# A unit's row maxima finished seven steps ahead of its first score in place of five, in a two-layer attention and mixture-of-experts kernel

## What was changed

One number is changed. The item at step t becomes (t + 7) % 16, on TensorE and VectorE alike. The last item of the next unit is in step 8 and no longer in step 10; two more items of unit 1 are computed ahead of unit 0, and unit 14 has two steps fewer with maxima.

```diff
 EPS = 1e-5
-LEAD = 5
+LEAD = 7
```

## The program it belongs to

```python
q = (x @ Wq + bq).reshape(Bn, Nn, H, d)      # Nn = 2048, H = 16, d = 16
k = (x @ Wk + bk).reshape(Bn, Nn, H, d)
v = (x @ Wv + bv).reshape(Bn, Nn, H, d)
scores = jnp.einsum('bnhd,bmhd->bnmh', q, k) / math.sqrt(d)
att = jax.nn.softmax(scores, axis=2)
attval = jnp.einsum('bnmh,bmhd->bnhd', att, v).reshape(Bn, Nn, Dn)
return attval + x
```

## The kernel as it stood

| | us |
|---|---|
| median of the runs (3 runs, 1091.69 to 1094.83) | 1092.51 |
| the profiled execution | 1092.85 |
| its span, first to last instruction | 1091.0 |
| PE busy | 944.5 |
| DVE busy | 856.0 |
| ACT busy | 674.9 |
| POOL busy | 296.8 |
| mean granted TensorE clock, share of full speed | 0.916 |

### Its profile

The page is one execution under the profiler, slowest core; times in us unless marked ns, Lnnn a source line. Parts: engine busy times, 40 slices in busy tenths (PEclk is TensorE's granted clock), DMA queues, the critical chain, the costliest instruction groups (busy, mean ns, idle before and its releaser), DMA issues.

```text
span 1091.0 us, 22102 instructions
## 1 busy us (share of the span) xinstructions
PE 944.5 (87%) x7744; PEld 426.7 (39%) x7744; DVE 856.0 (78%) x1204; ACT 674.9 (62%) x1300; POOL 296.8 (27%) x351
## 2 busy tenths in 40 slices
PE   4887989899899989999899898995969989797766
PEld 3442223223222222222232232222347778696545
DVE  6589979889889999899898898892537755746665
ACT  0222879779788888798797797794744334354112
POOL 2052894001000221100100010074435720314453
PEclk9999889989899998899998898898888989898888
DMA  7470000023110101001101001120001253343221
GB/s 174 120 127 30 18 9 6 13 70 110 30 27 9 30 12 25 28 6 33 28 6 33 28 6 31 37 34 2 6 6 55 81 160 99 92 135 108 59 67 58
DMA packets 90477, 54.81 MB, mean 50 GB/s; under 512 B 49334, under 2 KB 86038, under 8 KB 90390
## 3 DMA queue, kind: packets, MB, share of 16 engines
q1 hardware_dynamic: 82806, 43.52, 16.1%
q0 software_dynamic: 3072, 8.39, 2.5%
q10 hardware_dynamic: 4512, 1.67, 0.8%
HBM read 28.63 MB, written 22.54 MB: 47 GB/s over the span
## 4 chain that ended last, share of the span: by engine, by line
PE 29%; DVE 23%; issue 14%; SPq 13%; POOL 11%; DMA 5%; ACT 2%; ACTq 1%; DVEq 0%; POOLq 0%
DVE mxp L1433 14%; SPq L383 12%; PE ps L689 5%; PE ps L886 4%; PE ps L634 3%; PE ps L658 2%; PE ps L912 2%; DMA qst<-nmp 2%; PE ps L569 2%; POOL xt L2016 2%; PE ps L580 2%; DMA yg<-y_slots,slots 1%; PE ps L971 1%; PE ps L787 1%; DMA d_raw<-down_w 1%
## 5 line engine op out<-in xcount | busy, mean ns | idle before, releaser
L1433 DVE TENSOR_REDUCE mxp<-ps 128x2 f32<-128x1024 f32 x512 | 597.4, 1216 | 56.6 <-PE ps L634 55.4
L1147 ACT ACTIVATE prob<-ps 128x512 f32<-128x512 f32 x1024 | 553.5, 595 | 135.7 <-PE ps L658 102.9
L689 PE MATMUL ps<-prob,vp 128*32 128x256 f32 x4096 | 348.1, 414 | 14.6 <-ACT prob L1147 1.4
L634 PE MATMUL ps<-kst,qst 48*128 48x512 f16 x1024 | 211.3, 410 | 45.0 <-DMA qst<-nmp 34.8
L658 PE MATMUL ps<-qst,kst 50*128 50x512 f16 x1024 | 210.2, 404 | 10.3 <-DMA qst<-nmp 10.3
L689 PEld LDWEIGHTS ps<-prob,vp 128*32 128x32 f32 x4096 | 83.3, 111 | 202.1 <-ACT prob L1147 101.9
L634 PEld LDWEIGHTS ps<-kst,qst 48*128 48x128 f16 x1024 | 49.6, 93 | 274.4 <-issue 141.6
L658 PEld LDWEIGHTS ps<-qst,kst 50*128 50x128 f16 x1024 | 87.8, 96 | 50.6 <-ACT prob L1147 12.3
L2034 POOL TENSOR_TENSOR att_u<-o_x,rec 128x256 f32<-128x256 f32 x16 | 9.9, 620 | 255.6 <-DVE rec L1457 255.4
L1996 POOL TENSOR_SCALAR nms<-nmT 128x32 f32<-128x32 f32 x16 | 4.8, 300 | 209.8 <-DVE nmT L1444 193.7
L1690 DVE TENSOR_TENSOR hdt<-ps,sgt 128x176 f32<-128x176 f32 x46 | 15.6, 338 | 48.3 <-ACT sgt L1211 46.9
(11 more groups left out here) (271 smaller groups left out, 1151.1 us busy)
## 6 DMA issues: line engine op xcount, KB each, us to landing
xg<-x_slots SPq DMA_DIRECT2D x46, 128.0 KB, 2.1
y_slots<-ysb SPq DMA_DIRECT2D x46, 128.0 KB, 1.9
x_slots<-zero SPq DMA_DIRECT2D x10, 512.0 KB, 3.0
qst<-nmp SPq DMA_DIRECT2D x248, 0.5 KB
att_t<-att_u SPq DMA_DIRECT2D x248, 8.0 KB, 1.8
qst<-q_parts SPq DMA_DIRECT2D x96, 32.0 KB, 1.9
kst<-k_parts SPq DMA_DIRECT2D x24, 128.0 KB, 5.2
x<-x SPq DMA_DIRECT2D x4, 512.0 KB, 9.2
```

Of the source, the lines that this page charges most:

```text
L634: last = nc.tensor.matmul(ps[:, 2 * p + b, :], qst[rows, g, a, P * j:P * (j + 1)], kst[rows, GP * g + a, CH * m:CH * (m + 1)], start=True, ...
L689: last = nc.tensor.matmul(ps[VW * k:VW * (k + 1), 7, own], vp[:, g, t, k, :], prob[:, t % 2, k, own], start=t == 0 and half == 0, stop=t = ...
L1147: nc.scalar.activation(prob[:, t % 2, k, :], ps[:, banks[(G * t + k) % len(banks)], :], ACT.Exp, scale=exp_scale).then_inc(p_s, 1)
L1433: nc.vector.tensor_reduce(own, ps[:, 2 * p:2 * p + 2, :], AX.X, ALU.max).then_inc(mx_read, 1)
```

## Measured

Change in run time: -3.5%.

The change took the median from 1092.1 to 1053.0 us (four runs, 1048.4 to 1056.5; before 1084.6 to 1094.8), a ratio of 0.965 with a 95% interval of 0.958 to 0.972. The forecast was 1050.5. The eight runs together have their median at 1049.4.

What follows compares the result with a forecast made beforehand. TensorE was taken to rest at unit starts, waiting for row maxima ("qst<-nmp"), then run at low clock. Unit 15 starting 42.2 us earlier gave 1092.85 - 42.2 = 1050.6, median 1050.5 us; range 1045 to 1056, 8-in-10 range 1045 to 1062.

Steps and rivals of the forecast that it cites:

- (a): Ahead of unit 0: two extra maxima steps, 4.5 us, lie under unit 1's old rest; start stays 154.7, cost 0.
- (b): Unit 2: held by output transfers waiting for GpSimd's residual rows, so it still starts at 196.90; gain 0.
- (c): From unit 3: maxima ready 4.7 us earlier, rests of 2.33 us mean vanish, 2.3 us spare; SyncE keeps 2.5 us.
- (d): Units 3 to 13: 38.8 us each, so unit 14 starts at 663.1 instead of 702.7; gain so far 39.6 us.
- (e): Unit 15: down-weights load goes out at 660.5, start 50.3 us later at 710.8, 42.2 us earlier; rest about 9 us.
- (f): Behind unit 15: nothing is moved, all shifts by 42 us; 1092.85 less 42.2 gives 1050.6.
- The clock did not fall at the units' starts: Rival: clock still falls at some or all unit starts, 1.1 us each; 1056 to 1064, chance 0.12.
- SyncE did not become the bound: Rival: maxima DMAs wait for output DMAs on SyncE's queue, rests only cut; 1064 to 1078, chance 0.07.
- Nothing was slower: Rival: in units 1 to 14 the clock comes up later and falls within units; 1096, chance 0.03.

Runs made afterwards that it cites:

- the second profile: The changed kernel (LEAD 7) run and profiled once more, nothing else altered: 1048.0 us, ratio 0.961 against the kernel before.
- The last pair of kernels: Upper fp16 maxima stored only, down weights early, residual rows later, GpSimd waiting for `chosen`: 1036.9 us with LEAD 7, 1029.5 with LEAD 5.
- Moving the residual rows: LEAD 7 with down weights moved early, plus the second half of GpSimd's residual rows moved from units 0 and 1 into 2 and 3: 1036.2 us.
- the ranking first: LEAD 7, with GpSimd waiting for VectorE's `chosen` before its two long expert-stage operations: 1049.2 us, ratio 0.962.
- the weights early: LEAD 7, with down weights loaded, scaled and split earlier in the attention and `deviation` put behind unit 15's maxima split: 1044.5 us, ratio 0.957.
- half the stores: Kernel before (LEAD 5), storing and subtracting only the upper fp16 part of the maxima, eight DMAs a unit instead of 16: 1036.7 us, ratio 0.951.
- the late-start kernel with LEAD 5: Kernel before (LEAD 5) plus four unused VectorE reduces ahead of unit 0: 1096.4 us against 1097.1, ratio 1.002.

## Looking back

### Why the prediction was right, point by point

(a) **Unit 1.** Predicted at 154.7, came at 155.11 (153.78 in the second profile). The first score of unit 0, in before and in after:

```profile
110.47 0.66 PE L658 MATMUL ps<-qst,kst 50*128 50x512 f16 x2
```

```profile
115.40 0.66 PE L658 MATMUL ps<-qst,kst 50*128 50x512 f16 x2
```

It comes 4.9 us later, and unit 1 only 0.4: the 4.5 us did lie under the old rest. The last pair of kernels shows the price without that cover.

(b) **Unit 2.** Predicted at 196.9 with a rest of 3 to 4 us, came at 197.15 with 3.57 (195.81 with 3.56 in the second profile). Moving the residual rows removed it.

(c) **The rests before units 3 to 14.** All gone but 0.20 us before unit 4 (1.13 in the second profile). Unit 4 was not foreseen: (c) took SyncE's batches from unit 8, and behind the weight loads they are slower. Predicted to spare 2.3 us, measured 2.1 at unit 10; SyncE predicted 2.5, measured 2.9.

(d) **Length of a unit.** Predicted 38.8, measured 38.57 from unit 3 to 14 (unit 3 at 236.03). This term was mis-sized by 0.23 us, eleven times over: unit 14 came at 660.28, not 663.1. Of the 0.23, 0.06 is rounding (38.94 - 0.55 + 0.35 is 38.74). Another 0.07 is the last exponential, for which the estimate added 0.35 us and the wait seen is 0.28. The last 0.10 was in the 38.94 that the estimate started from, a unit that still had a rest at each end, and isn't broken down further.

(e) **Unit 15.** The load went out at 658.17 (predicted 660.5), and unit 15 started 49.6 us behind it (predicted 50.3), at 707.72 (predicted 710.8), after 9.73 us (predicted about 9). Of those 0.7 us 0.4 are a slip: the 50.3 were counted from TensorE's start of unit 14, 702.74, and the load went out at 703.14, 49.9 us ahead of unit 15. The 3.1 us come from (d), 2.6 by the start of unit 13 (621.71, predicted 624.3), and the rest from the path behind it.

(f) **Everything behind only shifts.** This is the step that failed in the first profile and held better in the second. The end part took 338.0 us before, 347.0 and 339.8 after. The work is the same, but a shift moves VectorE's operations against GpSimd's and the clock varies, and the prediction took only the clock for uncertain there. It made up for the too small gain of (e): the forecast's 42.2 us stand against 45.3 at unit 15 less 9.0 in the first profile, 36.3, and 46.3 less 1.8 in the second, 44.4 (1091.0 - 1046.6). So the time of 1050.5 is near the middle of eight runs at 1046 to 1057, and that it is so near is in part luck: two errors of opposite sign helped. The prediction gave the clock in the last 340 us some 2 us; the two profiles differ by 7.2 there, 3.1 of it by the clock and 4.3 by the collision.

**The rivals.** The clock did not fall at the units' starts: 1.00 over 417 us, though each start keeps two pauses of 0.28 and 0.66 us. The rule that the prediction cites for it from the Trainium skill (TensorE: Matmul & The Clock Gate, "A second HAM failure mode: psum-queue depth-cycling"), that short pauses between groups of matmuls are enough to make the clock swing, is not borne out in this stage. What went with a low clock was a longer rest: the clock fell to 0.50 behind each of the 14 rests of before (2.05 to 4.56 us), and behind those of 2.26, 2.49 and 3.06 us in the kernels with eight steps, with the ranking first and with six steps. It stayed at 1.00 behind rests of 0.48 us (six steps), 0.88 (the weights early), 1.13 (the change again) and 1.45 (half the stores, unit 2). SyncE did not become the bound with seven steps except before unit 4, but its slack of 0.5 us with eight, and unit 4's 3.06 us with six, show that it was a near rival and a real mechanism. Nothing was slower.

### What to carry to other kernels

A wait at the start of every round is a chain that is longer than its lead: write down the chain (here VectorE, GpSimd, 16 DMAs on one queue, and the 1.1 us until the last has landed) and compare it with the lead in us. Lengthening the lead and shortening the chain both remove the wait, but only the shorter chain also helps the first and the last rounds, where something else holds it; the lead's fill in front is free only as long as some wait there covers it, so reconsider it once the other waits are gone. And a gain read at the end of the loop is not yet one at the end of the kernel: profile twice before a few us behind it are explained.

### What the runs showed of the hardware that was not expected

Some VectorE operations beside a long GpSimd one wait until that one is done: 0.18 us became 2.44, 0.19 became 2.36, 0.43 became 2.60, 0.69 became 2.94, beside GpSimd operations of 2.3 to 2.4 us. What this costs depends on which VectorE operation is hit, so a shift of 1 us elsewhere can bring it onto the path or take it off.

With the same work, and in both a rest of TensorE of 1.82 us some 17 us earlier and none over 1 us since, the granted clock was 0.50 in one execution of a kernel and 1.00 in another of the same kernel at the same place. It was 0.50 there in the late-start kernel with LEAD 5 too, so it isn't tied to the change. What decides it isn't settled here; a rest of over 2 us is not the only thing that a low clock can follow.
